# A two-layer graph kernel: message and maxima banks doubled in the first pass, scan and addition moved one and two groups further behind

## The diff under test

Messages of even and odd groups go to banks 2 and 3 (before: one bank, and another for the last group alone), turned maxima to banks 4 and 6 (before: 6, and 7 for the last group), and the turned rows of both parities share bank 0 (source half) and bank 1 (destination half), where each parity had a pair of its own. On VectorE the scan comes five groups behind and the addition seven, the statistics of y eight, ScalarE's normalization of y eleven; the store of y is issued one step later. On TensorE the transposes back come five steps behind instead of three, and the end of the pass is written out, with the messages of the last group but one ahead of the last group's transposes. The pair of groups left over (`chain_y(LAST - 7)`) is done in the second pass, behind its fourth group (`n == 3`). The second part of `flags` has a semaphore of its own, `s_flags_rest` (its declaration and two uses are cut here, as is the matching `(n + 8) // 2 % 2` in `links_y`).

```diff
@@ -183,10 +183,10 @@
         bank = [ctx.enter_context(nc.psum_tensor(f"bank{i}", [P, 512], F32)) for i in range(8)]
 
         def messages(n):
-            return bank[5] if n == LAST else bank[4]
+            return bank[2 + n % 2]
 
         def maxima(n):
-            return bank[7] if n == LAST else bank[6]
+            return bank[4 + n % 2 * 2]
 
         def reach(n):
             u = n % SLOTS
...
@@ -313,7 +314,7 @@
         PIECE = 8 * P
         PIECES = N // PIECE
         assert (N - PIECES * PIECE) % 16 == 0
-        LATE = 9
+        LATE = 11
         A_GATHERS = 2 * TPG * 16
         GATHERS = TPG * 16
         QUARTER = EP // 4
...
@@ -376,7 +377,7 @@
                     over(sp, a_spilled, n - SLOTS, 16)
                     sp.dma_start(table_rows(0, n), by_tile(segment(n))).then_inc(a_spilled[n % SLOTS], 16)
 
-                in_order(G, [(2, keep_xs), (0, src_a), (2, copy_a), (9, spill)])
+                in_order(G, [(2, keep_xs), (0, src_a), (2, copy_a), (10, spill)])
 
                 def ea_b(n):
                     u = n % SLOTS
...
@@ -722,7 +723,7 @@
                 if n == 0:
                     dve.wait_ge(s_flags, 16)
                 if n == SLOTS:
-                    dve.wait_ge(s_flags, 32)
+                    dve.wait_ge(s_flags_rest, 16)
                 dve.tensor_tensor_scan(run[:, d, :], flags[:, n * GE:(n + 1) * GE], messages(n)[:, :],
                                        run[:, 1 - d, GE - 1:GE], ALU.mult, ALU.max).then_inc(a_max, 1)
 
...
@@ -738,13 +739,13 @@
             def chain_a(n, with_y):
                 yield from norm_links(n // 2 % 2, 0, W_ALL if with_y else W_Y)
                 if with_y:
-                    yield from links_y(n - 6, a_links_y)
+                    yield from links_y(n - 8, a_links_y)
 
             def chain_y(n):
                 stats_y(n - 1)
                 if n < G:
                     stats_y(n)
-                for _ in norm_links((n + 6) // 2 % 2, W_Y, W_ALL):
+                for _ in norm_links((n + 8) // 2 % 2, W_Y, W_ALL):
                     pass
                 for _ in links_y(n, b_links_y):
                     pass
...
@@ -786,19 +787,19 @@
                 if n >= 2:
                     st.wait()
                     applies(n - 2, tiles_a(n - 2), a_turned, a_normed)
-                if n >= 6:
-                    stats_y(n - 6)
+                if n >= 8:
+                    stats_y(n - 8)
                 reach_a(n + 1)
                 over(dve, a_gathered, n, A_GATHERS)
                 stats(n, 0, tiles_a(n))
-                chain = chain_a(n, n >= 7) if n % 2 else iter(())
+                chain = chain_a(n, n >= 9) if n % 2 else iter(())
                 next(chain, None)
-                if n >= 4:
-                    max_a(n - 4)
+                if n >= 5:
+                    max_a(n - 5)
                 next(chain, None)
                 next(chain, None)
-                if n >= 5:
-                    add_y(n - 5)
+                if n >= 7:
+                    add_y(n - 7)
                 for _ in chain:
                     pass
 
...
@@ -806,8 +807,10 @@
             st.wait()
             applies(LAST - 2, tiles_a(LAST - 2), a_turned, a_normed)
             applies(LAST - 1, tiles_a(LAST - 1), a_turned, a_normed)
+            max_a(LAST - 5)
+            add_y(LAST - 7)
             max_a(LAST - 4)
-            add_y(LAST - 5)
+            add_y(LAST - 6)
             over(dve, a_gathered, LAST, A_GATHERS)
             stats(LAST, 0, tiles_a(LAST))
             chain = chain_a(LAST, False)
...
@@ -816,15 +819,16 @@
             max_a(LAST - 3)
             next(chain)
             next(chain)
-            add_y(LAST - 4)
+            add_y(LAST - 5)
             for _ in chain:
                 pass
             st.wait()
             applies(LAST, tiles_a(LAST), a_turned, a_normed)
             max_a(LAST - 2)
-            add_y(LAST - 3)
+            add_y(LAST - 4)
             find_rows()
             max_a(LAST - 1)
+            add_y(LAST - 3)
             add_y(LAST - 2)
             max_a(LAST)
             add_y(LAST - 1)
...
@@ -855,6 +859,8 @@
                     pass
                 if n == 1:
                     chain_y(LAST - 5)
+                if n == 3:
+                    chain_y(LAST - 7)
 
             def applies_b(n):
                 st.wait()
...
@@ -964,32 +970,40 @@
             def turn_a(n):
                 d = n % 2
                 over(pe, a_normed, n)
-                over(pe, a_relu, n - 2)
-                turn(bank[d], lambda j: tile(xn, d, j))
-                turn(bank[2 + d], lambda j: tile(xn, d, TPG + j)).then_inc(a_turned, 1)
+                over(pe, a_relu, n - 1)
+                turn(bank[0], lambda j: tile(xn, d, j))
+                turn(bank[1], lambda j: tile(xn, d, TPG + j)).then_inc(a_turned, 1)
 
             def messages_a(n):
-                d = n % 2
+                d, dest = n % 2, messages(n)[:, :]
                 over(pe, a_relu, n)
-                if n < LAST:
-                    over(pe, a_max, n - 1)
-                else:
-                    over(pe, a_signs, 2 * n)
-                dest = messages(n)[:, :]
+                over(pe, a_max, n - 2)
                 pe.matmul(dest, weight("w0_src"), hs[:, d, :], start=True, stop=False)
                 pe.matmul(dest, weight("w0_dst"), hd[:, d, :], start=False, stop=True).then_inc(a_msg, 1)
 
             def back_a(n):
                 d = n % 2
                 over(pe, a_max, n)
-                if n < LAST:
-                    over(pe, a_y, n - 1)
-                else:
-                    over(pe, a_signs, 2 * n + 1)
+                over(pe, a_y, n - 2)
                 turn(maxima(n), lambda j: tile(run, d, j)).then_inc(a_back, 1)
 
-            in_order(G, [(1, turn_a), (0, lambda n: keys_a(n, 0)), (2, messages_a), (0, lambda n: keys_a(n, 1)),
-                         (3, back_a)])
+            for n in range(0, G):
+                if n >= 1:
+                    turn_a(n - 1)
+                keys_a(n, 0)
+                if n >= 2:
+                    messages_a(n - 2)
+                keys_a(n, 1)
+                if n >= 5:
+                    back_a(n - 5)
+            messages_a(LAST - 1)
+            back_a(LAST - 4)
+            turn_a(LAST)
+            back_a(LAST - 3)
+            messages_a(LAST)
+            back_a(LAST - 2)
+            back_a(LAST - 1)
+            back_a(LAST)
 
             def turn_y_b(n):
                 d, m = n % 2, mirrored(n)
...
@@ -1110,8 +1124,8 @@
                 d = n % 2
                 over(act, a_turned, n)
                 over(act, a_msg, n - 2)
-                act.activation(hs[:, d, :], bank[d][:, :], ACT.Relu)
-                act.activation(hd[:, d, :], bank[2 + d][:, :], ACT.Relu).then_inc(a_relu, 1)
+                act.activation(hs[:, d, :], bank[0][:, :], ACT.Relu)
+                act.activation(hd[:, d, :], bank[1][:, :], ACT.Relu).then_inc(a_relu, 1)
 
             def bias_a(n):
                 over(act, a_msg, n)
...
@@ -1147,7 +1161,7 @@
             def norm_y_b(n):
                 if n < LATE:
                     m = mirrored(n)
-                    if m > LAST - 7:
+                    if m > LAST - 9:
                         act.wait_ge(b_links_y, (n + 1) // 2 + 1)
                     else:
                         act.wait_ge(a_links_y, m // 2 + 1)
```

More of the change, by code:

```diff
@@ L215, in gnn_kernel @@
         s_flags = sem("s_flags")
+        s_flags_rest = sem("s_flags_rest")
         s_keys = sem("s_keys")
@@ L339, in phases, with flags_in @@
                              ).then_inc(s_flags_dram, 16)
-                def flags_in(first, end):
+                def flags_in(first, end, done):
                     sp.dma_start(flags[:, first:end], same_dram[:, first:end].broadcast_to([P, end - first])
-                                 ).then_inc(s_flags, 16)
+                                 ).then_inc(done, 16)
                 def copy_x(first, rows_):
@@ L361, in src_a @@
                         sp.wait_ge(s_flags_dram, 16 * 2)
-                        flags_in(0, SLOTS * GE + 1)
+                        flags_in(0, SLOTS * GE + 1, s_flags)
                     if n == SLOTS - 1:
-                        flags_in(SLOTS * GE + 1, KT * KW + 1)
+                        flags_in(SLOTS * GE + 1, KT * KW + 1, s_flags_rest)
                 def keep_xs(n):
@@ L697, in links_y @@
                 lo, hi = max(n - 1, 0), min(n, LAST)
-                pair, q0, q1 = (n + 6) // 2 % 2, lo % 2, hi % 2 + 1
+                pair, q0, q1 = (n + 8) // 2 % 2, lo % 2, hi % 2 + 1
                 part = slice(lo * TPG, (hi + 1) * TPG)
```

## What the kernel has to compute

```python
edge_index = jnp.stack([src, dst])
h = jnp.maximum(_layernorm(x, axis=-1), 0.0)
# layer 0: a message per edge, maximum over the edges of a destination
xi, xj = h[dst], h[src]
msg = jnp.concatenate([xi, xj - xi], axis=-1) @ W + b
agg = jax.ops.segment_max(msg, dst, num_segments=x.shape[0])
x = x + jax.nn.relu(jnp.where(jnp.isfinite(agg), agg, 0))
h = jnp.maximum(_layernorm(x, axis=-1), 0.0)
# layer 1: row, col = src, dst; a three-layer MLP per edge, weighted by a softmax over all edges
alpha = jax.nn.softmax(att_in @ W_att + b_att, axis=0)
msg_in = jnp.concatenate([h[row], h[col], edge_attr], axis=-1)
g = jax.nn.gelu(msg_in @ W_m1 + b_m1)
g = jax.nn.gelu(g @ W_m2 + b_m2)
x = x + jnp.zeros_like(h).at[col].add(alpha * (g @ W_m3 + b_m3))
```

## The kernel as it stood

| what | value |
|---|---|
| time, median of 3 runs | 1077.89 us (1077.28 to 1078.19) |
| the profiled execution's own time, and its span | 1076.97 us, 1075.1 us |
| busy: PE (TensorE), DVE (VectorE), ACT (ScalarE), POOL (GpSimd) | 680.5, 750.4, 475.1, 758.2 us |
| mean granted TensorE clock, as a share of 2.4 GHz | 0.824 |
| first pass, 300 to 370 us: busy POOL, DVE, PE, ACT; clock | 53.24, 56.39, 38.66, 39.78 of 70 us; 0.82 |
| end of the first pass, 500 to 560 us: the same | 26.09, 55.10, 27.19, 25.75 of 60 us; 0.70 |
| second pass, 560 to 800 us: the same | 165.30, 195.33, 235.56, 135.50 of 240 us; 1.00 |
| last gather of the first pass begins, for 0.95 us | 503.53 us |
| first gather of the second pass begins | 531.69 us |

### Profiler output for the unedited kernel

The page is one execution under the profiler, slowest core; times in us unless marked ns, Lnnn a source line. Parts: engine busy times, 40 slices in busy tenths (PEclk is TensorE's granted clock), DMA queues, the critical chain, the costliest instruction groups (busy, mean ns, idle before and its releaser), DMA issues.

```text
span 1075.1 us, 13860 instructions
## 1 busy us (share of the span) xinstructions
PE 680.5 (63%) x3547; PEld 468.7 (44%) x3547; DVE 750.4 (70%) x2588; ACT 475.1 (44%) x1328; POOL 758.2 (71%) x796
## 2 busy tenths in 40 slices
PE   1356665565555576665449999999997456554520
PEld 1233342333333343333238888888874233322310
DVE  3478788788688688788988888888857544555440
ACT  1243555655645555646437555555555222222200
POOL 5777777777777777775277777777705777777775
PEclk9966778887878767788759999999999866788865
DMA  4645445545545455554324444443422222223320
GB/s 145 226 116 154 147 142 160 152 139 160 152 141 158 151 145 156 149 148 140 106 70 123 140 136 118 139 137 117 143 84 63 72 88 85 89 89 102 93 64 33
DMA packets 58342, 133.65 MB, mean 124 GB/s; under 512 B 17246, under 2 KB 18065, under 8 KB 57350
## 3 DMA queue, kind: packets, MB, share of 16 engines
q1 hardware_dynamic: 33030, 84.56, 24.3%
q0 software_dynamic: 25088, 47.56, 16.9%
q10 hardware_dynamic: 144, 0.63, 0.2%
HBM read 98.00 MB, written 64.16 MB: 151 GB/s over the span
## 4 chain that ended last, share of the span: by engine, by line
POOL 34%; DVE 30%; issue 20%; PE 8%; DMA 6%; ACT 1%; POOLq 0%; DVEq 0%; ACTq 0%
POOL out_dram L523 16%; POOL xs L455 11%; DVE xn L685 8%; POOL xd L455 8%; DVE bst L631 5%; DMA xd<-in_x_dram,idx_dst 5%; PE bank L931 4%; DVE run L726 3%; DVE hd L845 3%; DVE newton L642 2%; DVE rstd L642 2%; DVE big L732 1%; PE bank L1016 1%; PE bank L1017 1%; DVE var L642 1%
## 5 line engine op out<-in xcount | busy, mean ns | idle before, releaser
L523 POOL DMA_INDIRECT out_dram<-aux,idx_out x196 | 192.6, 983 | 95.2 <-issue 59.4
L455 POOL DMA_INDIRECT xs<-table,idx_y x196 | 186.0, 949 | 77.0 <-issue 56.0
L455 POOL DMA_INDIRECT xs<-in_x_dram,idx_src x196 | 187.5, 957 | 66.0 <-issue 60.5
L455 POOL DMA_INDIRECT xd<-in_x_dram,idx_dst x196 | 188.6, 962 | 59.7 <-issue 59.4
L979 PE MATMUL bank<-hs,wp 128*128 128x512 f32 x98 | 86.6, 981 | 169.3 <-DVE run L726 169.3
L931 PE MATMUL bank<-ident,xn 128*128 128x128 f32 x784 | 129.2, 304 | 63.6 <-DVE xn L685 61.0
L931 PEld LDWEIGHTS bank<-ident,xn 128*128 128x128 f32 x784 | 106.0, 159 | 139.6 <-DVE xn L685 87.9
L631 DVE BATCH_NORM_STATS2 bst<-xs 128x6 f32<-128x128 f32 x392 | 84.3, 277 | 106.1 <-DMA xd<-in_x_dram,idx_dst 105.5
L931 PE MATMUL bank<-ident,run 128*128 128x128 f32 x392 | 78.8, 336 | 105.0 <-DVE run L911 102.1
L1118 ACT ACTIVATE bank<-bank,wp 128x512 f32<-128x512 f32 x49 | 32.5, 663 | 203.5 <-PE bank L980 203.5
L685 DVE TENSOR_SCALAR xn<-xs,mean,rstd 128x128 f32<-128x128 f32 x392 | 111.5, 364 | 1.8
(11 more groups left out here) (132 smaller groups left out, 1449.2 us busy)
## 6 DMA issues: line engine op xcount, KB each, us to landing
out_dram<-in_x_dram SPq DMA_DIRECT2D x48, 512.0 KB
table<-xs SPq DMA_DIRECT2D x49, 256.0 KB, 2.2
table<-big SPq DMA_DIRECT2D x49, 256.0 KB, 3.9
xd<-table SPq DMA_DIRECT2D x49, 256.0 KB, 2.7
aux<-in_src_dram SPq DMA_DIRECT2D x49, 200.0 KB
aux<-in_eaT_dram SPq DMA_DIRECT2D x49, 128.0 KB, 2.7
xs<-in_x_dram,idx_src POOLq DMA_INDIRECT x196
xd<-in_x_dram,idx_dst POOLq DMA_INDIRECT x196
```

Source lines behind the costliest of these rows:

```text
L455: pool.indirect_dma_start(tile(buf, u, j), None, source, bass.IndirectOffsetOnAxis(ap=index[:, c:c + 1], axis=0)).then_inc(done[u], 16)
L523: pool.indirect_dma_start(out, bass.IndirectOffsetOnAxis(ap=idx_out[:, c:c + 1], axis=0), tile(aux, u, j), None, bounds_check=last_row, oo ...
```

## Measured

Slower: a run takes 0.92% more time than it did.

The changed kernel took 1087.56 us (median of 8 runs, 1085.07 to 1089.18), the kernel before beside it 1077.97 us: 9.6 us slower, ratio 1.0092, interval 1.0080 to 1.0104. The profiled execution took 1085.45 us, span 1083.8 us.

What follows compares the result with a forecast made beforehand. The prediction took GpSimd to set the first pass's pace, with 0 us from the steady part. Tail 2 us plus second-pass arithmetic 1.5 us gave +3.5 us, predicted as 1081.2 us, range 1077.5 to 1085.

Steps and rivals of the forecast that it cites:

- The steady part gains nothing: First pass up to its last gather: GpSimd sets the pace, gathers wait for almost nothing (5.2 us), so 0 us.
- The two banks take the long waits from TensorE and ScalarE: First pass: banks for messages and turned maxima remove those engines' long waits, which are off the path; 0 us gained.
- The tail costs 1.2 to 2.6 us: End of first pass: one more scan and two more additions after the loop, about 2.6 us, less up to 1.4.
- the claim that VectorE works there without a break: First pass's tail: from 496 us VectorE works unbroken until the last addition, whose store the second pass's gathers await.
- the 1.4 us that were forecast as possible: First pass's tail: a normalization may move out of its collision with a GpSimd memset, giving back up to 1.4 us.
- 1.5 us of the arithmetic's 4.4 us stay in the second pass, since TensorE is nearly full there: Second pass, fourth group: one more pair's statistics and link arithmetic, 4.4 us of VectorE; +1.5 us taken, bounds 0 to 4.4.
- The forecast's own upper bounds, 2.6 and 4.4 us: Highest costs allowed: 2.6 us for the first pass's tail, 4.4 us for the pair's arithmetic in the second pass.
- Its sum of 3.5 us: Whole kernel: 2 us for the tail plus 1.5 us for the second pass's added arithmetic, +3.5 us.
- The other side of the forecast: First pass: gathers wait for VectorE, 5.2 us come back, tail's additions hide; about 1074 us; faster by over 0.2%: 0.12.

## Afterwards

### Why the prediction was right in its direction and too small in its sizes

The change made the kernel 9.6 us slower, 1077.97 to 1087.56 us, ratio 1.0092 (1.0080 to 1.0104). The main cause has two halves. First, one more pair of groups has its statistics and link arithmetic done at the fourth group of the second pass, where TensorE (3.20 us) and GpSimd (3.42 us) stand waiting for VectorE: with that arithmetic left out of the changed kernel its loss fell from 9.6 to 4.7 us. Second, in the tail of the first pass two scans need transposes that stand behind a messages matmul in TensorE's order, and the first of them waited 2.50 us: with the transposes put first in the last two steps of the loop the loss fell from 9.6 to 5.4 us. With both edits together the kernel took 1078.57 us beside 1078.70 of the kernel before.

- "The steady part gains nothing": right. Its gathers run back to back in both kernels, each 0.3 us behind the last, and the last one of the pass starts at 503.53 us before and 503.65 us after the change. The two banks put on the kernel before, with nothing else, gave a ratio of 1.0010 (1.0000 to 1.0019).
- "The two banks take the long waits from TensorE and ScalarE": wrong, though it cost nothing. In the changed kernel the messages matmul still waits 149.6 us for the scan between 100 and 480 us, before it was 146.7, and ScalarE waits 165.4 us for the messages, before 163.1. The second bank lets the messages of a group start once the scan of two groups before is done, instead of one; but the change also issues the scan one group later. Bank and lag cancel. Only with the banks put on the kernel before and nothing else did that wait go, and it came back at the transposes (92.0 and 82.2 us).
- "The tail costs 1.2 to 2.6 us": mis-sized, it cost 3.7, and the term that failed is the claim that VectorE works there without a break, so that only its added work counts. In the kernel before that was nearly so (one break of 0.63 us, at the last addition). The work was counted well: one scan and one addition fall ahead of the last group's statistics, one addition behind them, 2.4 us in all, and the normalization that had collided with GpSimd's memset (2.54 us) took 1.11 us, which gave back the 1.4 us that were forecast as possible. Left out was a new wait. The scan of group LAST-4 needs the transposes back of LAST-6 (its output buffer), and in the new order these stand behind the messages of LAST-3, which wait for the scan just ahead. In the loop a whole group's work lies between two scans and hides that; in the tail they follow each other. The wait was 2.50 us in one profile of the changed kernel. In that of the kernel without the pair's arithmetic it was 4.19 us, where TensorE's clock was 0.72 instead of 1.00. The tail grew by 3.7 us in the first of these: 2.4 of work, 2.5 of the wait, 0.3 of a second one, less 1.4. Taking away the first wait alone let one of 2.03 us appear at the next scan, and the time hardly moved (1086.93 us). With both gone the tail took 29.2 us, 1.0 more than before, which is the 2.4 less the 1.4.
- "1.5 us of the arithmetic's 4.4 us stay in the second pass, since TensorE is nearly full there": this is the step that failed most. The arithmetic took in fact 4.55 us of VectorE, and cost 4.9 us (left out of the changed kernel), 5.5 us (left out of the one with the transposes first, 5.4 against -0.1) and 6.6 us (the same amount of work on constant data put into the kernel before). A full TensorE would hide a VectorE delay only if it had work in store. At the fourth group it had little: its unbroken run had begun at 559.11 us in the changed kernel, and it ran dry at 565.9, for 3.20 us in the changed kernel and 3.93 us in the one with spare work. And the pass is bound by TensorE from there on, at 197.12 of 200 us busy from 600 to 800 us, so little can be caught up. The forecast's own upper bounds, 2.6 and 4.4 us, make 7.0, still under 9.6. (Its sum of 3.5 us on 1077.89 gives 1081.4; it says 1081.2.)
- The cost is larger than the VectorE work, and the windows put that down to the clock, which falls with the gap. In the kernel before the granted clock is 1.00 from 565 us on. With the spare work it is at 0.50 for 5.2 us of work behind the gap of 3.93 us, and in the changed kernel for 3.1 us of work behind the gap of 3.20. Half of that is lost: by this estimate 3.9 + 2.6 = 6.5 us, where 6.6 were measured, and 3.2 + 1.6 = 4.8 us, where 4.9 were. The Trainium skill, page "TensorE: Matmul & The Clock Gate", section "HAM oscillation — how this bites in real kernels", describes such a fall back to half clock when the array waits between bursts of work; these windows (0.50 behind stops of 3.93 and 3.20 us) agree with it.
- The other side of the forecast, a gain through a shorter round of VectorE, fell with the gathers, which wait no less and no more than before (4.9 us in the same stretch, 5.2 before).

What stays open: the tail's added VectorE work less the collision should be about 1 us. The kernel with both edits shows -0.1 us, with an interval of 0.2% about it, while its tail took 28.9 us and that of the one with the transposes first 29.2, against 28.2 before; but the tail was 28.7 with the banks alone and 27.8 with the spare work, so whether that 1 us is there can't be told. With the transposes first the time fell by 4.2 us and the tail's mark by 2.7. The profile of the changed kernel was of an execution 2.1 us under its median, and more of its executions may have the longer wait (4.19 us); no profile shows that. That the longer tail wait and the second pass's excess over TensorE's stop follow from the clock rests on profiles and an estimate, not on an experiment that moved the clock alone.

### What to carry to other kernels

An added lag of a software pipeline is paid at its ends: list what comes due behind the loop, and go through the order of every engine there, because two steps that a whole group's work held apart now follow each other, and an in-order engine between them turns into a wait. A buffer and a lag in the same loop can cancel, so look at which iteration's release an instruction waits for, not at the number of buffers. Work moved to the start of the next stage was paid in full here, and more (4.55 us of work, 4.9 to 6.6 us of time), where the engine that bounds that stage had little in store and its clock had only just risen. Price it there; whether it would be cheaper earlier, in the idle time of the steady loop, or later in the stage, no run here tried.

### What the runs showed of the hardware

- A stop of TensorE shortly after its clock had risen brought the clock back to its lower level, in three profiles at the same place of the second pass. After 3.93 us (the kernel before with spare work) TensorE worked 5.2 us at a granted clock of 0.50, after 3.20 us (the changed kernel) 3.1 us, after 4.38 us (the changed kernel with the transposes first) 3.4 us. In the kernel before, without the stop, the clock stayed at 1.00.
- The length of the stop alone did not decide it. In the tail of the first pass a stop of 1.79 us was followed by the lower level where the clock had risen 1.5 us before the stop (risen at about 505.5 us, stop from 507.0, fallen at 508.9, the changed kernel without the last pair), and by no fall where it had risen 2.3 us before (risen at 504.0, stop from 506.3, the changed kernel). In the kernel before, a stop of 2.97 us from 514.9 us left the clock at 1.00, to which it had risen at about 502.8 us.
- A GpSimd memset of one partition by 2048 elements took 1.80 us and held back one VectorE normalization piece, which took 1.69 us, where others take about 0.3: the four pieces took 2.54 us together beside it and 1.11 us without. The Trainium skill, page "SBUF — State Buffer", section "Who interferes with whom", says that a `tensor_scalar` can take the port pair shared with GpSimd and that one of the two then fully blocks; the two rows (2.54 and 1.11 us) agree. In the changed kernel the memset ran beside a scan and small link operations, and none of them took visibly longer.
- The same 128x512 messages matmuls took 1.97 and 1.89 us in one execution and 1.10 and 1.02 us in another at the same place, with a granted clock of 0.72 and 1.00.
